# The second layer as one block of steps, fewer keys in layer 0's attention, and row sums by two fp32r passes

## The chip, the cores and the metric

The kernel is one program on all 8 cores of one Trainium2 chip. Each core computes its own slice of tokens; none sends to another. The metric is device time in microseconds of the slowest core. Engines are named as in the profile: PE (TensorE matmuls), PEld (its weight loads), DVE (VectorE), ACT (ScalarE), POOL (GpSimd), SP (SyncE, which issues the DMAs).

## What is computed

Two layers over x of 1024 tokens by 256, all in fp32. Cut to what matters:

```python
# layer 0: two attentions on the same input, combined with routed experts
a = attn_a(layernorm(x))            # 16 heads, 4 kv heads, D=128, q and k layernormed, rope, causal
b = attn_b(rmsnorm(x)) + residual   # 16 heads, 4 kv heads, D=128, rope, causal
ht = rmsnorm(b)
top2 of ht @ gate_w, softmax over the two
for e in range(8):                  # FF = 896
    out += we[:, None] * (silu(ht @ w1[e]) * (ht @ w3[e]) @ w2[e])
# layer 1: window attention and routed experts with adapters
q, k = rope(x @ wq), rope(x @ wk)   # 16 heads, 4 kv heads, DQK=128;  v: DV=16 per head
band  = (j <= i) & (j > i - 64)
front = (j < 32) & (j <= i - 64)    # every row sees its 64-key window and the first 32 keys
attn = softmax(q k^T / sqrt(128) + mask) @ v ;  y = attn @ wo
gate_up  = gate_up_proj[e] + 2 * lora_A^T lora_B^T   # rank 16; the same for the down projection
out += weight of e (top 2 of 8) * down(silu(gate) * up)      # I = 128
```

The second layer's output is x plus y times the silu of the expert sum.

## The kernel before

**Slices.** A core owns 116 tokens and computes with NS = 212 rows: the first 32 tokens of the sequence (FRONT) and 180 others (its own 116 and the 64 before them). The 180 are QT = 6 tiles of QB = 30 tokens; with the 4 heads of a kv group a tile has ROWS = 120 rows, and the front one has FROWS = 128. `SLOTS` cuts the 212 rows into 122 and 90 for the partitions, `KEYS` into 106 and 106.

**Stage 1, `layer0_attentions` (line 384 on).** NGR = 8 groups (4 kv heads of each attention) of 7 tiles, in the order 0, 1, 2, 3, front, 4, 5. Every engine walks the same steps s, each with the work that is due in it by tables of offsets. For tile s, PE makes the scores of all T = 1024 keys in two halves of 512, three fp32r products each (`split3`, lines 63 to 65: high by high, high by low, low by high), into the one bank `psS`; DVE adds the mask and finds the maximum (`masked`, L1013); ACT takes the exponential and the row's sum (`power`, L858). Two steps later PE transposes the rows in blocks of 128 keys (`turn`, L722), and ACT and DVE split them into high and low parts (`high` L866, `low` L1019). PE's `score(s)` waits until `masked(s-1)` is done. After tiles 1, 3 and 5 of a group (part q is two tiles) the values follow: 24 products over 8 blocks of keys, 240 columns wide (368 with the front tile), and the sums of the rows, which must lie along the free dimension: DVE takes the `reciprocals` (L1027, L1028), POOL multiplies the identity by them (`diagonal`, L1158, L1161), PE multiplies ones by that in fp32 (L743, L744), ACT copies it (`sums`, L873), DVE scales (`scaled`). In a step DVE's order is: low parts of heads, additions, `scaled`, `rope`, `reciprocals`, `masked`, `low`, statistics.

**Stage 2, `layer0_experts` (line 1540 on).** 56 steps (8 experts by 7 blocks): PE `up(n)` (L1613, fp32) and, LAG = 4 steps later, `down` (three fp32r products), with tanh, two multiplications, and high and low parts on ACT, DVE and POOL between. SP loads the experts' weights two steps at a time (768 KB) through a ring of 4, and after the first six also the chunks of the next layer's `w_qkv_c`.

**Stage 3, `prep_stage` (line 98 on).** Normalises x, turns it, multiplies it by the projections in 8 rounds (2 of keys, 2 of values, 4 of queries of 1024 columns) with two banks `psJ`, ropes on DVE (L263, L264) with an addition on POOL (L292), turns the heads (L207) and copies them on ACT (L234). SP loads masks, adapters (`lora`, 16 rows) and all of the second layer's expert weights in this stage.

**Stage 4, `layer1_attention_and_experts` (line 1205 on).** 28 tiles (4 groups of 7), each over all NS = 212 keys (front: 106). Per step s: PE `score(s)` (L1317, fp32, two banks), `turn(s-3)` (L1325); DVE `masked` (L1459) and `reciprocal` (L1464); ACT `power` (L1412) and `probs_out` (L1420); POOL `share` (L1534). `values` come once per three or four tiles over 360 or 488 columns (L1337). An expert every third step: `fold` multiplies its adapters in fp32 over 16 rows (L1356, L1360), DVE adds that to the weights (`add_folded`, L1471), then `up` (L1370), `gate_tanh` (L1432), `gated` (L1476, L1480), `down` (L1379), `take` (L1491). Routing (`top_of_softmax`) stands in step 4. At the end one projection of 8 products into `psU` (L1403), two last operations on DVE for each slot, and two output DMAs.

Between stages stands a barrier of all engines. A fp32 product appears in the trace as two records, each of two passes.

## Time and profile before

| | us |
|---|---|
| median of 3 runs | 632.82 (632.76 to 654.76) |
| the profiled execution | 634.25 |
| its span, slowest core (core 6) | 632.5 (the cores: 627.5 to 632.5) |
| PE, PEld busy | 545.3 (86%), 471.3 (75%) |
| DVE, ACT, POOL busy | 371.4 (59%), 310.7 (49%), 245.6 (39%) |
| mean granted clock of TensorE | 0.943 |
| DMA | 45.44 MB, mean 72 GB/s |

Busy time is the union of an engine's instructions. A matmul's record holds its latency too, so what one costs in a run of them is the distance between two starts. A granted clock of 1.00 is 2.4 GHz and 0.50 is 1.2 GHz. "Released by" is the last semaphore event before an instruction's start.

### The profile page before, as it was taken

The page shows a single profiled execution, that of the slowest core. Times are in us where ns is not written, and L with a number is a line of the kernel's source. Part 1 is how long each engine was busy: PE and PEld are TensorE (multiplying, and loading weights), DVE is VectorE, ACT ScalarE, POOL GpSimd, SP SyncE. Part 2 cuts the span into 40 slices and gives each one's busy share as a digit, 9 for nine tenths or more (in the row PEclk, how much of TensorE's full clock was granted, in tenths as well). Part 3 has the DMA queues.
Part 4 walks back from the last instruction along what each step waited for, and adds up shares of the span by engine and source line. Part 5 has one row for each costly group of instructions (what it writes and reads, how often), then busy time and mean ns, then how long its engine had stood idle before and what let it go on. Part 6 is the DMA issues. An engine that isn't in the chain of part 4 may idle for free. (4 is left out here: it accounts for less than half of the span.)

```text
span 632.5 us, 9948 instructions; the slowest of 8 cores (627.5 to 632.5 us)
## 1 busy us (share of the span) xinstructions
PE 545.3 (86%) x3300; PEld 471.3 (75%) x3300; DVE 371.4 (59%) x1015; ACT 310.7 (49%) x771; POOL 245.6 (39%) x301
## 2 busy tenths in 40 slices
PE   1768799999989889898889859999999859789994
PEld 0656788988879788786778749999999824567772
DVE  3683878656787666867766425655555444344541
ACT  2545677574775775766745403443444301224451
POOL 1122667444385584764641101232322314212330
PEclk9967899999999999999899987999999979559998
DMA  7360100200202002010010118965555072000000
GB/s 194 95 169 24 34 1 2 84 1 4 80 2 84 2 1 84 1 34 1 2 33 1 34 41 301 301 209 173 197 189 176 13 190 96 1 1 2 0 2 14
DMA packets 21921, 45.44 MB, mean 72 GB/s; under 512 B 2423, under 2 KB 14079, under 8 KB 21871
## 3 DMA queue, kind: packets, MB, share of 16 engines
q1 hardware_dynamic: 21871, 44.81, 22.7%
q8 instruction: 27, 0.44, 0.3%
q14 instruction: 23, 0.19, 0.1%
HBM read 44.59 MB, written 0.22 MB: 71 GB/s over the span
## 5 line engine op out<-in xcount | busy, mean ns | idle before, releaser
L1613 PE MATMUL e_psU<-e_xt,e_w_raw 128*128 128x212 f32 x448 | 91.2, 349 | 0.4 <-DMA e_w_raw<-in_w_experts 0.4
L1613 PEld LDWEIGHTS e_psU<-e_xt,e_w_raw 128*128 128x128 f32 x448 | 79.7, 194 | 0.7 <-DMA e_w_raw<-in_w_experts 0.5
L858 ACT ACTIVATE l_pr<-l_pr,l_nm 120x1024 f32<-120x1024 f32 (+1 forms) x56 | 58.5, 1045 | 40.0 <-DVE l_nm L1013 40.0
L866 ACT ACTIVATE l_pth<-l_psP 128x480 fp32r<-128x480 f32 (+1 forms) x104 | 51.4, 543 | 40.3 <-PE l_psP L722 39.8
L1782 POOL TENSOR_TENSOR e_gl<-e_gf,e_gh 128x212 fp32r<-128x212 f32 x56 | 35.8, 641 | 90.8 <-ACT e_gh L1671 90.8
L1019 DVE TENSOR_TENSOR l_ptl<-l_psP,l_pth 128x480 fp32r<-128x480 f32 (+1 forms) x104 | 60.7, 622 | 9.3 <-ACT l_pth L866 9.1
L63 PE MATMUL l_psS<-l_kh,l_qh 128*120 128x512 f32 (+1 forms) x104 | 44.9, 432 | 23.2 <-DVE l_nm L1013 23.2
L1013 DVE CUSTOM_DVE_ANT_0 l_pr<-l_psS,g_mask 120x1024 f32<-120x1024 f32 x48 | 58.2, 1212 | 4.7 <-PE l_psS L65 4.4
L63 PE MATMUL l_psJ<-l_wh,l_xh 128*128 128x256 f32 (+2 forms) x148 | 51.8, 350 | 7.9 <-ACT l_vraw L826 6.8
L63 PE MATMUL l_psO<-l_pth,l_vh 128*128 128x240 f32 (+1 forms) x192 | 56.0, 292 | 1.9 <-DVE l_ptl L1019 1.9
L65 PE MATMUL l_psO<-l_pth,l_vl 128*128 128x240 f32 (+1 forms) x192 | 53.8, 280 | 0.0
L64 PE MATMUL l_psO<-l_ptl,l_vh 128*128 128x240 f32 (+1 forms) x192 | 53.7, 280 | 0.0
L1665 ACT ACTIVATE e_th<-e_psU 128x212 f32<-128x212 f32 x56 | 19.4, 347 | 66.9 <-PE e_psU L1613 66.9
L722 PE MATMUL l_psP<-g_ident,l_pr 120*128 120x120 f32 x392 | 50.5, 270 | 0.0
L1161 POOL TENSOR_SCALAR l_diag<-g_ident,l_rr 120x120 f32<-120x120 f32 x48 | 27.5, 584 | 57.8 <-DVE l_rr L1028 57.8
L1705 DVE SCALAR_TENSOR_TENSOR e_th<-e_th,e_psU 128x212 f32<-128x212 f32 x56 | 20.9, 373 | 48.8 <-ACT e_th L1665 48.6
L722 PEld LDWEIGHTS l_psP<-g_ident,l_pr 120*128 120x128 f32 x392 | 44.8, 143 | 6.0 <-issue 0.2
L65 PE MATMUL l_psJ<-l_wh,l_xl 128*128 128x256 f32 (+2 forms) x148 | 47.1, 318 | 0.0
L64 PE MATMUL l_psJ<-l_wl,l_xh 128*128 128x256 f32 (+2 forms) x148 | 47.0, 317 | 0.0
L1534 POOL TENSOR_SCALAR l_pr<-l_pr,l_rr 120x212 f32<-120x212 f32 (+1 forms) x28 | 21.8, 777 | 54.5 <-DVE l_rr L1464 54.4
L63 PEld LDWEIGHTS l_psS<-l_kh,l_qh 128*120 128x120 f32 (+1 forms) x104 | 19.1, 184 | 30.1 <-issue 26.8
L64 PE MATMUL l_psS<-l_kl,l_qh 128*120 128x512 f32 (+1 forms) x104 | 40.4, 388 | 0.0
(231 smaller groups left out, 1417.1 us busy)
## 6 DMA issues: line engine op xcount, KB each, us to landing
e_w_raw<-in_w_experts SPq DMA_DIRECT2D x28, 768.0 KB, 5.3
kvc_w_raw<-in_w_experts SPq DMA_DIRECT2D x4, 768.0 KB, 11.3
c_raw<-in_w_qkv_c SPq DMA_DIRECT2D x5, 512.0 KB, 7.1
l_wraw<-in_w_qkv_b SPq DMA_DIRECT2D x4, 512.0 KB, 7.0
l_woraw<-in_w_o_b SPq DMA_DIRECT2D x4, 512.0 KB, 4.1
l_wraw<-in_w_qkv_a SPq DMA_DIRECT2D x4, 512.0 KB, 5.0
l_woraw<-in_w_o_a SPq DMA_DIRECT2D x4, 512.0 KB, 3.5
l_pr<-in_x SPq DMA_DIRECT2D x2, 512.0 KB, 3.6
```

The lines of the kernel that those rows point to most:

```text
L63: pe.matmul(out, wh, xh, start=start, stop=False)
L64: pe.matmul(out, wh, xl, start=False, stop=False)
L65: return pe.matmul(out, wl, xh, start=False, stop=stop)
L722: mm = pe.transpose(psP[f % NPB][:, j * r:(j + 1) * r], pr[0:r, s % NPR, y * P:(y + 1) * P], G["ident"][0:r, 0:r])
L858: act.activation(x, x, ACT.Exp, scale=-1.0, bias=nm[0:r, c:c + 1], accum_out=rs[0:r, s:s + 1]).then_inc(probs, 1)
L866: act.activation(split_probs(pth, s, b), bank_of(s, b), ACT.Copy).then_inc(pt_hi, 1)
L1013: dve.tensor_tensor_reduce(out=pr[0:r, s % NPR, 0:n], in0=psS[0:r, 0:n], in1=m, scale=-1.0, scalar=BIG, op0=ALU.add, op1=ALU.min, accum_ou ...
L1019: dve.tensor_tensor(split_probs(ptl, s, b), bank_of(s, b), split_probs(pth, s, b).bitcast(F32), ALU.subtract).then_inc(pt_lo, 1)
L1161: x = pool.tensor_scalar(diag[0:ROWS, c:c + ROWS], G["ident"][0:ROWS, 0:ROWS], rr[0:ROWS, f:f + 1], None, ALU.mult)
L1534: pool.tensor_scalar(x, x, rr[0:r, s:s + 1], None, ALU.mult).then_inc(shares, 1)
L1613: mm = pe.matmul(psU[n % NU][:, j * NS:(j + 1) * NS], W.raw[:, i % W.ring, c:c + P], xt[:, k, :], start=k == 0, stop=k == KT - 1)
L1782: pool.tensor_tensor(gl[:, n % G4, :], gf[:, n % G4, :], gh[:, n % G4, :].bitcast(F32), ALU.subtract).then_inc(g_lo, 1)
```

## The change

1. **Layer 0's keys.** `keys_of` gives tile x the keys that causality leaves on the last core: 896, 904, 964, 964, 1024, 1024 (front: 128, as before) in place of 1024; scores, masking, exponential and blocks follow it.
2. **Row sums.** `diag` and ones become fp32r. DVE writes the reciprocal, a rounded copy, and the rest (with drains between); POOL multiplies the identity by both in one operation for two tiles; PE makes two fp32r products in place of fp32 ones.
3. **Adapters.** Loaded during layer 0's experts to three places of a tile with 80 rows (0 to 15, 32 to 47, 64 to 79), which POOL has cleared; ACT rounds them there, DVE turns two of the three copies, each in the columns where it is wanted, into low parts. One fp32r pass over 80 rows then gives all three products of a fold. The second layer's expert weights, `wo` and masks are loaded in that stage too.
4. **The second layer.** `prep_stage` and stage 4 become one block `layer1` of 40 steps, from FIRST = -8 to 31: projections are 10 rounds of 512 columns at steps -8, -7, -6, -5, 3, 6, 10, 13, 17, 20; rounds and folds share one bank `psJ` in the order of `products`, so each waits for the one before to be read. A tile has its own keys: 62, 92, 122 (tiles 0 to 2), 32 (front), 128 (tiles 3 to 5: 96 of the window and the 32 front ones, two products). `values` are one product per tile. LAG is 2, an expert comes every fourth step, and the projection is in two halves, the first ahead of the last tiles.

The diff cut to its core:

```diff
@@ layer0_attentions
+    def needed(x):
+        return T - (QT - 1 - x) * QB
+    def keys_of(s):
+        if is_front(s):
+            return P
+        x = tiles[s][1]
+        return (NT - 1) * P if needed(x) <= (NT - 1) * P else needed(x // PT * PT + PT - 1)
...
-                for y in range(NT):
+                for y in (*range(NT - 2), NT - 1, NT - 2):
+                    skip = sum(keys_of(s - PT + 1 + j) <= y * P for j in range(PT)) * ROWS
...
-                    pe.matmul(psP[f % NPB][:, 0:FROWS], G["ones"][0:FROWS, :], diag[0:FROWS, 0:FROWS], start=True, stop=True)
-                pe.matmul(psP[f % NPB][:, FROWS:COLS], G["ones"][0:ROWS, :], diag[0:ROWS, FROWS:COLS], start=True,
-                          stop=True).then_inc(filled, 1)
+                for part in range(2):
+                    mm = pe.matmul(psP[f % NPB][:, lo:COLS], ones[:], diag[:, part, lo:COLS], start=part == 0, stop=part == 1)
...
-                dve.reciprocal(rr[0:ROWS, s - PT + 1:s + 1], rs[0:ROWS, s - PT + 1:s + 1]).then_inc(recip, 1)
+                t = slice(s - PT if with_front(q) else s - PT + 1, s + 1)
+                dve.reciprocal(rr[:, t], rs[:, t])
+                dve.drain()
+                dve.tensor_copy(rparts[:, t, 0], rr[:, t])
+                dve.drain()
+                dve.tensor_tensor(rparts[:, t, 1], rr[:, t], rparts[:, t, 0].bitcast(F32), ALU.subtract).then_inc(recip, 1)
@@ layer0_experts
+                j = i - W.ring
+                if j < 3:
+                    if j == 0:
+                        sp.wait_ge(lr_clear, 1)
+                    sp.dma_start(L["lr"][32 * j:32 * j + R1, :, :], a["lora1"].rearrange("e r n -> r e n")).then_inc(lr_in, 16)
+                elif j - 3 < len(CHUNKS):
...
+                elif j - 9 < L["W"].groups:
+                    L["W"].load(sp, j - 9)
+                elif j == 13:
+                    sp.dma_start(L["wo"][:], a["w_o_c"].rearrange("(h p) n -> p h n", p=P)).then_inc(L["wo_in"], 16)
...
+                act.activation(L["lh"][:, e, :], L["lr"][:, e, :], ACT.Copy).then_inc(lh_hi, 1)
...
+                dve.tensor_tensor(x, L["lr"][rows, e, c], x.bitcast(F32), ALU.subtract).then_inc(L["lh_lo"], 1)
...
+            pool.memset(L["lr"][:], 0.0).then_inc(lr_clear, 1)
@@ layer1
-    NSC, NPR, LAG = 2, 6, 3
-    EVERY = 3
+    NPR, LAG = 6, 2
+    EVERY, FOLD, UP, GATE, DOWN, TAKE = 4, (-8, -7), -5, -4, -3, -2
+    rounds = [("k", 0), ("k", 1)] + [(g, t) for g in range(HKV) for t in range(2)]
+    ROUND_AT = [-8, -7, -6, -5] + [PERG * g - 4 + 3 * t for g in range(1, HKV) for t in range(2)]
+    VALUES_AT, LOGITS, SHIFT, ROUTE = -4, -7, -6, -4
@@ layer1, PE
+            for s in range(FIRST, END):
+                if s in round_at:
+                    multiply(round_at[s])
...
+                if s - 2 in round_at:
+                    turn_heads(round_at[s - 2])
...
                 if 0 <= s - LAG < S_:
                     turn(s - LAG)
...
+                if 0 <= s - LAG - 1 < S_:
+                    values(s - LAG - 1)
+                if s - LAG - 2 == last_of[NHALF - 2]:
+                    project(0)
+            project(1)
@@ layer1, ACT
+            for s in range(FIRST, END):
+                if s - 2 in round_at:
+                    heads_copy(round_at[s - 2])
                 if 0 <= s - LAG < S_:
                     probs_out(s - LAG)
+                if 0 <= s < S_:
                     power(s)
...
+                if expert_at(GATE, s) is not None:
+                    gate_tanh(expert_at(GATE, s))
@@ layer1, DVE
+            for s in range(FIRST, END):
+                if 0 <= s < S_:
                     masked(s)
+                if s in round_at:
+                    rope(round_at[s])
...
+                if 0 <= s < S_:
+                    reciprocal(s)
@@ layer1, POOL
+            for s in range(FIRST, END):
+                if s in round_at:
+                    add(round_at[s])
+                if 0 <= s - 1 < S_:
+                    share(s - 1)
```

## Rows read from the trace of the kernel before

**Rows 1.** Stretches: us, busy (count) of PE, PEld, DVE, ACT, POOL, clock, DMA, GB/s.
```profile
0.00:373.00 373.00, 317.55 (x2100) 279.05 (x2100) 245.69 (x618) 222.28 (x499) 174.73 (x209) 0.97 0.14 41
373.00:509.00 136.00, 126.37 (x800) 125.16 (x800) 74.02 (x203) 51.81 (x147) 36.57 (x57) 0.96 0.56 186
509.00:544.50 35.50, 25.68 (x92) 13.18 (x93) 14.15 (x21) 6.13 (x18) 12.59 (x7) 0.84 0.45 127
544.50:616.00 71.50, 68.30 (x279) 49.56 (x280) 34.11 (x162) 26.90 (x97) 20.13 (x26) 0.84 0.00 1
```

**Rows 2.** Stretches of the second layer, for the clock; columns as in rows 1.
```profile
530.00:540.00 10.00, 7.91 (x37) 4.23 (x35) 5.62 (x5) 3.18 (x10) 5.31 (x3) 0.98 0.00 0
...
549.00:553.00 4.00, 4.00 (x17) 3.01 (x15) 1.22 (x8) 0.98 (x4) 1.10 (x2) 0.50 0.00 0
...
570.00:610.00 40.00, 40.00 (x190) 29.65 (x189) 21.21 (x89) 18.72 (x66) 13.61 (x18) 1.00 0.00 0
```

**Rows 3.** Timeline, layer 0's attention: start us, us, engine, line, operation, [idle before].
```profile
267.99 0.16 DVE L1028 RECIPROCAL l_rr<-l_rs 120x2 f32<-120x2 f32 x1
268.07 1.20 DVE L1013 CUSTOM_DVE_ANT_0 l_pr<-l_psS,g_mask 120x1024 f32<-120x1024 f32 x1
...
269.43 0.36 PE L63 MATMUL l_psS<-l_kh,l_qh 128*128 128x256 f32 x1 [1.27 <-DVE l_nm L1013]
```

**Rows 4.** Timeline of PE, end of layer 0's last values and its row sums.
```profile
365.77 0.27 PE L65 MATMUL l_psO<-l_pth,l_vl 128*128 128x240 f32 x1
...
365.88 0.39 PE L743 MATMUL l_psP<-l_diag,g_ones 128*128 128x128 f32 x2
...
366.10 0.57 PE L744 MATMUL l_psP<-l_diag,g_ones 120*128 120x240 f32 x2
```

**Rows 5.** Groups by form: count | busy us, mean ns | idle before.
```profile
L1459 DVE CUSTOM_DVE_ANT_0 l_pr<-l_psS,kvc_front 128x106 f32<-128x106 f32 x4 | 1.1, 265 | 1.8 <-PE l_psS L1317 1.8
L292 POOL TENSOR_TENSOR pc_m<-pc_m 106x512 f32<-106x512 f32 x2 | 2.5, 1266 | 8.7 <-DVE pc_m L264 8.7
L263 DVE TENSOR_TENSOR pc_m<-pc_psJ,c_tk 106x512 f32<-106x512 f32 x2 | 1.4, 692 | 6.5 <-PE pc_psJ L194 6.5
L1471 DVE SCALAR_TENSOR_TENSOR kvc_w_raw<-l_psF,kvc_w_raw 128x512 f32<-128x512 f32 x8 | 5.5, 692 | 3.8 <-PE l_psF L1356 3.1
L858 ACT ACTIVATE l_pr<-l_pr,l_nm 128x128 f32<-128x128 f32 x8 | 3.3, 409 | 0.0
L1534 POOL TENSOR_SCALAR l_pr<-l_pr,l_rr 128x106 f32<-128x106 f32 x4 | 2.2, 562 | 11.8 <-DVE l_rr L1464 11.8
```

**Rows 6.** Chain that ended last, in the routing: start us, us, what.
```profile
559.39 0.17 DVE l_g L350
...
559.62 0.18 DVE l_val L352
...
563.04 0.39 DVE l_th L1476
```

**Rows 7.** Timeline of GpSimd, start of layer 0's experts.
```profile
375.58 0.73 POOL L1779 TENSOR_TENSOR e_rstd<-e_rin,g_mhalf 128x2 f32<-128x2 f32 x1 [12.02 <-DVE e_rin L1735]
...
388.89 0.64 POOL L1782 TENSOR_TENSOR e_gl<-e_gf,e_gh 128x212 fp32r<-128x212 f32 x1 [12.58 <-ACT e_gh L1671]
```

**Rows 8.** Timeline of PE, first products of the second layer.
```profile
512.86 3.70 PE L194 MATMUL pc_psJ<-c_raw,kvc_xf 128*106 128x512 f32 x8 [0.26 <-ACT kvc_xf L239]
```

**Rows 9.** Chain that ended last, one cycle of the second layer's steps.
```profile
602.94 0.36 PE l_psS L1317 x2
...
603.51 1.06 PE l_psF L1356 x4
604.57 1.63 PE l_psU L1370 x8
...
608.14 0.87 PE l_psY L1379 x4
```

**Rows 10.** Chain that ended last, its last projection.
```profile
621.38 3.73 PE l_psU L1403 x16
```

**Rows 11.** Timeline of DVE, its last operation.
```profile
626.45 0.42 DVE L1525 TENSOR_TENSOR l_sg<-l_sg,g_x 90x256 f32<-90x256 f32 x1
```

More of the change, by code:

```diff
@@ L1245, in rows_of, with is_late, keys_of, window_start @@
         return FROWS if is_front(s) else ROWS
-    def main(y):
-        return FROWS + y * HALF
-    with Scope(nc, name) as S:
-        pr = S.sb("pr", [P, NPR, NS])
-        pt = S.sb("pt", [P, 2, PW])
+    def is_late(s):
+        return not is_front(s) and tiles[s][1] >= HQ
+    def keys_of(s):
+        return FRONT if is_front(s) else P if is_late(s) else FRONT + (tiles[s][1] + 1) * QB
+    def window_start(i):
+        return FRONT + (i + 1) * QB - LATE
+    def columns_of(s):
+        if is_front(s):
+            return slice(0, FROWS)
+        c = FROWS + (tiles[s][1] % HQ) * ROWS
+        return slice(c, c + ROWS)
@@ new lines, in value_set, with rows_in_round, round_needed @@
+    def value_set(s):
+        return tiles[s][1] - HQ + 1 if is_late(s) else 0
+    def rows_in_round(r):
+        kind, t = rounds[r]
+        return KEYS[t][1] if kind == "k" else SLOTS[t][1]
+    def round_needed(s):
+        g, i = tiles[s]
+        return 3 + 2 * g + (1 if is_late(s) else 0)
+    fills, products = [], [("fold", 0)]
+    for s in range(FIRST, END):
+        if s - 2 in round_at:
+            fills.append(("heads", round_at[s - 2]))
+        if 0 <= s - LAG < S_:
+            fills.append(("probs", s - LAG))
+        if s in round_at:
+            products.append(("round", round_at[s]))
+        for part in range(2):
+            e = expert_at(FOLD[part], s)
+            if e is not None and (e or part):
+                products.append(("fold", 2 * e + part))
@@ L1309, in _, with turn_x, multiply @@
         def _(pe):
+            def turn_x(t):
+                n = SLOTS[t][1]
+                pe.wait_ge(normed, t + 1)
+                for k in range(KT):
+                    mm = pe.transpose(x_bank(t)[:, k * P:k * P + n], xs[0:n, t, k * P:(k + 1) * P], G["ident"][0:n, 0:n])
+                mm.then_inc(x_turned, 1)
+            def multiply(r):
+                kind, t = rounds[r]
+                n, c = rows_in_round(r), 0 if kind == "k" else 2 + kind
+                o = KEYS[t][0] if kind == "k" else SLOTS[t][0]
+                pe.wait_ge(C["in"], 16 * (c + 1))
+                pe.wait_ge(x_out, NX)
+                wait_product_bank(pe, product_no["round", r])
+                for k in range(KT):
+                    mm = pe.matmul(psJ[0:n, 0:GW], xf[:, k, o:o + n], C["raw"][:, k, CHUNKS[c]], start=k == 0, stop=k == KT - 1)
+                mm.then_inc(product, 1)
@@ L1511, in _ @@
                     gated(expert_at(GATE, s))
+                for part in range(2):
+                    e = expert_at(FOLD[part], s)
+                    if e is not None and (e or part):
+                        add_folded(e, part)
                 if expert_at(TAKE, s) is not None:
                     take(expert_at(TAKE, s))
[L1514 to L1516 removed]
+                if 0 <= s < S_:
+                    reciprocal(s)
             for t, (_, n) in enumerate(SLOTS):
```

607 lines of the change are left out of this document (285 added, 322 removed).

## The prediction

> **What bounds the kernel now.** I read the table of stretches first, with its granted clock, then the list of waits by releaser, the groups of instructions by form, and last the timeline and the chain of waits where two engines take turns. The profiled execution took 634.25 us with a span of 632.5 us on its slowest core; the median of the unprofiled runs, 632.82 us, lies 1.4 us below that execution's time. I make the sum in the span and take the saving off the median.
>
> The span has four parts [rows 1]: attention of layer 0 to 373 us (PE busy 317.6 us), experts of layer 0 to 509 us (PE busy in all but 10 us), the second layer's preparation to 544.5 us (PE busy 25.7 of 35.5 us), and its attention and experts from there. So the second layer costs 509 to 632.5 us, 123.5 us. In it the clock matters: PE is busy all of 549 to 553 us at a granted clock of 0.50, half speed, and all of 570 to 610 us at 1.00 [rows 2].
>
> In layer 0's attention PE is not simply the bound. Scores have one bank, so the next tile's scores wait until DVE has masked the last. The timeline of one tile shows it: a reciprocal, the masking 0.08 us behind it, then PE starting scores after 1.27 us of idleness, released by DVE's maximum [rows 3]. A group has 7 tiles, and `reciprocals` stands ahead of `masked` at positions 1, 3 and 5 of them. Of the 23 such tiles that have scores after them, 20 are followed by these within 0.16 us of the maximum as in this row, so DVE is the later one there; after the other positions it is mostly PE. Anything put ahead of `masked` there is paid in full; PE work is paid only in the other four intervals.
>
> **Part 1: fewer keys in layer 0.** By `needed`, tiles 0 to 5 keep 896, 904, 964, 964, 1024 and 1024 keys; 368 columns go per group. A product of 240 fp32r columns follows the last by 0.11 us [rows 4], 0.46 ns a column. Masking: 1.20 us for 1024 against 0.27 us for 106 [rows 3, 5], about 1.0 ns a column. Where PE sets the pace, tile 0 gives 3 x 128 x 0.46 ns = 0.16 us and one transposition (a pass of 128 columns, 0.11 us in rows 4), tile 2 another 0.08 us; where DVE does, tile 1 gives 0.12 us and tile 3 0.06 us. The shorter product of the last key block (120 columns) has no row; between no gain and 0.05 us each, I take none. The last group, without projections beside it, gains scores and masking both: some 0.8 us. Sum: 7 x 0.5 + 0.8 = 4.3 us gained.
>
> **Part 2: row sums.** Before, the front's 128 fp32 columns took two records, 0.22 us (365.88 to 366.10), so 240 columns take 0.42 us [rows 4]. Two fp32r products over 240 columns make 0.22 us, over 368 0.33 us. PE gains 0.2 us, twice, and 0.3 us once a group, all in intervals where PE sets the pace: 0.7 us x 8 = 5.5 us. DVE pays: one reciprocal becomes reciprocal, drain, copy, drain, subtraction. Two small operations with a drain between start 0.23 us apart [rows 6], against 0.08 us from the reciprocal to the masking [rows 3]: about 0.45 us more, three times a group, straight ahead of the masking: 24 x 0.45 = 10.8 us, 10 us after the reciprocal that falls away in the tile with the front. Its bounds are 0.2 and 0.6 us each, 5 to 14 us. GpSimd's diagonals change little (one wider operation for two); their sums are asked for some 3 us after they end, so half a us later is covered. Parts 1 and 2 together: -4.3 - 5.5 + 10 = +0.2 us, from -6 to +6; call it 0.
>
> **Part 3: the experts of layer 0 as cover.** Three adapter loads, four weight groups, `wo` and eight small mask loads join SP's queue there; ScalarE gets 8 roundings of 896 columns (0.9 us each), DVE 32 small subtractions (12 us together at its rate per column). PE is busy throughout, DVE 74.0 and ScalarE 51.8 of 136 us [rows 1], and `down` runs 4 steps behind `up`, so all of it is covered; uncovered DVE's part alone would be 12 us. DMA runs at a share of 0.56 there and the second layer's four groups come beside layer 0's for some 17 us; a load has three groups, 12 us, of reserve. One thing can be late: GpSimd clears `lr`, 7,168 elements a row, before its first subtraction, which began at 388.89 us; it is free from 376.3 us on [rows 7]. Its two-input operation takes 1.27 us for 512 [rows 5], 2.5 ns each, so 18 us at most and 5 us of delay; at 1 ns, nothing. I take 0.5 us. The Trainium skill (GPSIMD Engine Reference, Elementwise: side-by-side cycle accounting) has 1.03 cycles an element for bodies with few operations, by which I estimate 6 us and no delay; the sum would be 0.5 us less.
>
> **Part 4: the second layer's three stretches.** *Until the first scores.* Before: 35.5 us. After, start and turned x stand as they were: the first product started 3.9 us into the stage, and its eight records in 3.70 us, of which four have 512 columns, tell of half clock [rows 8]: 3.4 us for the first product, 1.7 us for one at full clock. Now one bank takes products and folds in turn, so each of the four rounds waits for the rope of the last: product 1.7 us, then two DVE operations of 0.69 us [rows 5], a fold and its addition between. That puts the last rope at 19.5 us. DVE then does the routing, which took 3.65 us from its second drain, 559.39 us, to the gate at 563.04 us [rows 6] and an estimated 0.2 us before, gate 0.75, two additions of 0.69 [rows 5] and an estimated 0.4 us, and PE `down(0)`, `up(1)` 2.3 us: the first scores at 27.5 us. Gain 8 us. Masks, adapters and weights have been there since the stage before.
>
> *The 28 tiles.* Before: 70.7 us (544.5 to 615.2), PE-bound; one cycle shows its prices [rows 9]: scores 0.36, folding 1.06 (the other part some 0.6), up 1.63, down 0.87 us. After, PE's work is: scores 16 x 0.2 + 24 x 0.2 = 8 us (a late tile needs two products, each bound by its 120 loaded columns), turns 2.9, values 28 x 0.21 = 5.9, six rounds of 1.7 + 0.4 = 12.6, folds at one pass 2, ups 8.5 to 9.8, downs 6, first half of the projection 1.9 us: 48 us. That is not what it will take, since with LAG 2 the ring between engines closes. ScalarE's order puts `probs_out(s-2)` ahead of `power(s)`: transposition 0.3, copy 0.3, exp 0.41 + 0.2, reciprocal 0.16, share 0.56 us [rows 5] and hand-overs I estimate at 0.4 make 2.2 us per two steps. In the step with a gate, DVE has the tanh's wait, 0.36 + 0.37, and the addition of 0.69 us ahead of `reciprocal`: +1.75 us; with `take` +0.4. Four steps: 2.2 + 2.2 + 1.75 + 0.4 = 6.6 us, against 5.0 us of PE work. Seven times: 46 us. Each round adds more: product 1.7, scores and masking 0.8, rope 1.4, GpSimd's addition 1.27, and only then the share of the tile before, 0.56: 5.9 us with the hand-overs where 2.2 to 4 stood, of which I count 3.5: 21 us. Together 67 us to a 29th tile, 65.5 us to the start of the last. Bounds: 50 us (the ring is wholly filled) and 73 us (every round 4.5 us). Gain 5 us.
>
> *The tail.* Before, 17.2 us from the last scores: the last projection alone took 3.73 us, and 5.6 us followed the last DVE operation, which ended at 626.87 us [rows 10, 11]. Now half the projection and one finish come earlier, and the last tile is one of 128 keys: 0.35 + 0.6 + 0.2 + 0.6 + 0.4 + 0.4 + 0.3 + 0.5, projection 1.9, finish 0.85: 5.5 us, and 5.6 us as before. 11.1 us; gain 6.1 us.
>
> *Clock.* From 509 to 616 us the mean clock was 0.84 [rows 1]: 16% of 107 us, or 34 us at half clock, at most 17 us lost, and all that is within the before figures. After, PE is busy about 14 of the first 27 us and 48 of 66 after that. At 79% busy (530 to 540 us) the clock stood at 0.98 [rows 2]. I allow 3 us for rounds and ups at half clock.
>
> Second layer: -8 - 5 - 6.1 + 3 = -16.1 us. With 0 and +0.5: span 632.5 to 617, time 632.8 - 15.6 = 617 us.
>
> **Rivals.** *A, stalls are filled (tiles near PE's work).* ScalarE and DVE wait less than I add because hand-overs overlap. For it: 68.3 of 71.5 us were PE-busy before [rows 1], so the old order had no ring. Against it: GpSimd's 1.27 us stands ahead of `share` in one queue. At 56 us for the tiles, time 607 us; at the bounds of parts 1 and 2 as well, 601 us. *B, the saving is only the tail's and the start's.* Rounds cost 4.5 us, the reciprocals 0.6 us each: tiles 71.5, layer 0 +4: 627 us. *C, slower: the clock.* PE now waits every 1 to 2 us. If it stays at half clock through the tiles, its 48 us become 96 us and the start grows by 8 us: 617 + 28 + 8 - 3 = 650 us. It uses up the whole saving once half clock costs 16 us, that is, held for 32 us or more of PE's work. For it: 549 to 553 us, at half clock though busy 4.00 of 4.00 us. Against: the clock was 0.98 again at 530 to 540 us, in the dense products, and six rounds of dense products are spread through the tiles. The Trainium skill (TensorE: Matmul & The Clock Gate, HAM oscillation) says that waits between bursts can hold a kernel alternating between the two rates, which speaks against this change; no row here shows such an alternation within a stage. *D, the weights are not there:* if the extra loads delay layer 0's experts or come late, up to 5 us: 622 us.
>
> **Numbers.** Mine 0.45, A 0.2, B 0.2, C 0.07, D 0.08. What can be told from no change is about 2%, 12.7 us: below 620.2 or above 645.5 us. Mine spans 610 to 624 us, and some three quarters of it lies below 620.2; with A and a little of D: faster 0.6. B and the rest: same 0.33, slower 0.07. The range of 8 in 10 reaches from A's 602 us to B's far side, 630 us.
>
> **What would show it.** Right: in layer 0, 0.45 us more from the reciprocal to the masking, PE idle more before the scores behind it, and PE's busy time there less by 8 us or more; first scores of the second layer 27 to 28 us after its start; PE idle behind GpSimd's share after each round; no wait for weights. Wrong: PE idle under 5 us in the tiles (A); DVE's three small operations under 0.3 us together; a granted clock of 0.50 over 30 us of the second layer (C); PE idle on weights in layer 0's experts (D).

## The result and the profile after

| | before | after |
|---|---|---|
| median | 632.9 us (10 runs) | 674.3 us (9 runs) |
| ratio | | 1.065, interval 1.063 to 1.068 |
| span, slowest core (core 6 in both) | 632.5 us | 673.7 us (the cores: 657.1 to 673.7) |
| mean granted clock, that core | 0.943 | 0.913 |
| PE busy | 545.3 us | 547.3 us |

The change made the kernel slower by 41 us, 6.5%, where I forecast 617 us. The stretches, cut where those of [rows 1] are (columns: stretch, its us, busy us with counts of PE, PEld, DVE, ACT and POOL, granted clock, DMA share, GB/s):

```profile
0.00:381.70 381.70, 317.52 (x2076) 280.50 (x2076) 248.59 (x660) 218.53 (x499) 171.56 (x185) 0.96 0.15 40
381.70:529.30 147.60, 128.40 (x800) 126.01 (x800) 92.44 (x235) 57.83 (x155) 43.66 (x58) 0.94 0.70 207
529.30:566.10 36.80, 24.75 (x87) 15.21 (x88) 15.76 (x59) 3.99 (x12) 6.29 (x6) 0.69 0.00 0
566.10:673.70 107.60, 76.63 (x323) 58.60 (x321) 36.36 (x142) 27.80 (x114) 22.27 (x34) 0.79 0.01 3
```

The last line of [rows 1] ends at 616 us. The kernel before from its first scores to its end, to set beside the last line here:

```profile
544.50:632.50 88.00, 75.74 (x308) 53.91 (x308) 37.56 (x173) 30.51 (x107) 21.76 (x28) 0.85 0.01 3
```

Against [rows 1]: attention of layer 0 8.7 us longer, its experts 11.6, the second layer until its first scores 1.3, and from there to the end 19.6. PE's busy time has hardly changed in any line (from the first scores to the end 76.6 us, where 75.7 stood); what has changed is how long it waits, and the clock of the last two lines, 0.69 where 0.84 stood and 0.79 where 0.85 stood.

*Attention of layer 0.* The same place in a group as in [rows 3], all engines, lines left out:

```profile
226.28 0.16 DVE L856 RECIPROCAL l_rr<-l_rs 128x2 f32<-128x2 f32 x1
226.51 0.17 DVE L858 CAST l_rparts<-l_rr 128x2 fp32r<-128x2 f32 x1
226.76 0.16 DVE L860 TENSOR_TENSOR l_rparts<-l_rr,l_rparts 128x2 fp32r<-128x2 f32 x1
226.90 1.16 DVE L843 CUSTOM_DVE_ANT_0 l_pr<-l_psS,g_mask 120x964 f32<-120x964 f32 x1
...
228.22 0.48 PE L65 MATMUL l_psS<-l_kh,l_qh 128*128 128x256 f32 x1 [1.83 <-DVE l_nm L843]
```
```profile
224.00:228.20 4.20, 2.39 (x21) 2.18 (x20) 3.98 (x12) 2.66 (x8) 2.89 (x5) 1.00 0.00 0
228.40:231.60 3.20, 3.20 (x16) 3.18 (x17) 1.72 (x5) 3.20 (x8) 2.09 (x2) 0.50 0.00 0
```

From the reciprocal to the masking 0.62 us, where 0.08 stood; PE's gap 1.83 us, where 1.27 stood. And right behind that gap the granted clock is 0.50 for some 3.4 us: PE is busy all of 228.4 to 231.6 us, at half speed. Core 6 does not show all of it in the 8.7 us: from the first masking to the last it took 14.3 us longer than before, but ahead of the first masking, where the change does next to nothing, it stood 3.4 us at half clock, and 17.1 us before. That is luck of this core, some 5 us.

*The start of layer 0's experts.* The timeline of DVE, POOL and PE there:

```profile
385.16 6.39 DVE L1806 TENSOR_SCALAR e_xs<-g_x,e_rstd 122x256 f32<-122x256 f32 x2 [0.82 <-POOL e_rstd L1849]
```
```profile
385.08 6.07 POOL L1850 MEMSET c_lr<- 80x7168 f32 x1
```
```profile
391.35 0.97 PE L1685 MATMUL e_psU<-g_ident,e_xs 122*128 122x122 f32 x4 [10.48 <-DVE e_xs L1806]
...
419.30 0.47 PE L65 MATMUL e_psY<-e_whi,e_gh 128*122 128x256 f32 x1 [3.82 <-POOL e_gl L1853]
```

VectorE's normalising of x, 0.61 us for both tiles before, takes 6.39 us and ends with GpSimd's clearing. Later PE stands for 3.8 and 0.9 us; the releaser named is GpSimd, but the list of waits for 384 to 440 us shows what was late behind it:

```profile
ACT e_whi L1710 <- DMA e_w_raw<-in_w_experts: 19.1, 5, 6.7
```

(us in total, times, longest): ScalarE waits up to 6.7 us for a group of layer 0's own weights, and its rounding of the gate's output is queued behind that wait.

*The second layer.* The waits of PE from 566 to 661 us (us in total, times, longest), then the whole stretch, and the clock of seven stretches at its start, columns as above:

```profile
PE l_psJ L1296 <- DVE c_w_raw L1472: 7.6, 4, 2.5
...
PE l_psP L1267 <- POOL l_pr L1563: 5.6, 3, 2.6
PE l_psJ L1227 <- DVE c_w_raw L1472: 5.1, 2, 3.0
...
PE l_psJ L1296 <- DVE l_m L1449: 3.1, 2, 1.6
```
```profile
566.10:660.90 94.80, 70.85 (x297) 54.61 (x295) 33.09 (x132) 24.68 (x104) 21.07 (x32) 0.77 0.00 1
...
566.00:570.00 4.00, 2.03 (x12) 1.60 (x12) 2.31 (x10) 1.13 (x5) 0.47 (x1) 0.93 0.00 0
570.00:573.00 3.00, 3.00 (x8) 1.82 (x7) 1.15 (x5) 0.64 (x3) 0.51 (x1) 0.50 0.00 0
573.00:580.00 7.00, 5.19 (x32) 3.87 (x31) 2.93 (x10) 2.09 (x9) 2.18 (x3) 0.99 0.01 4
580.00:583.00 3.00, 2.76 (x9) 2.21 (x10) 1.04 (x6) 0.65 (x3) 0.60 (x1) 0.50 0.01 3
583.00:590.00 7.00, 4.39 (x21) 2.91 (x21) 2.63 (x10) 1.80 (x8) 2.42 (x3) 0.98 0.00 1
590.00:593.50 3.50, 3.50 (x19) 3.47 (x17) 0.27 (x3) 0.87 (x3) 0.45 (x1) 0.51 0.00 0
593.50:604.00 10.50, 6.41 (x32) 4.73 (x32) 4.81 (x18) 2.79 (x13) 3.04 (x5) 0.99 0.00 0
```

The larger waits are not in the ring that I had drawn, whose link is GpSimd's share (L1563), but for the product bank `psJ`: folds (L1296) and rounds (L1227) wait for DVE's addition (L1472). And the clock alternates between its two levels; each of the three falls shown lies in a gap of PE of 1.5 to 2.6 us or within 1.3 us behind one. Of the 94.8 us from first to last masking it stands at half for 44.4.

So the 94.8 us are made up of 24.0 us without a record of PE and 70.8 us with one, of which 41.6 ran at half clock. At full clock these would be 20.8 us, so the work is 50 us and the clock costs 21.

From here on "tiles" means this stretch of the second layer, from its first masking to its last. Idle is what PE's records leave free in it, and half is the time at a granted clock of 0.50; both are added up from the trace of one core. In the first four experiments whole dies of the chip often ran at a lower clock (the kernel before took 657.3 us beside them), so of those I read stretches of undisturbed cores and the time of an undisturbed execution where there was one.

### The profile page after: what moved, and what is told of

The parts are those of the page before. It is cut to its first block and busy times, and to the rows that moved or that the text cites. A ratio compares the mean times of both kernels' runs of the same rounds, so it can differ in the third digit from the quotient of the medians.

```text
span 673.7 us, 10080 instructions; the slowest of 8 cores (657.1 to 673.7 us)
## 1 busy us (share of the span) xinstructions
PE 547.3 (81%) x3284; PEld 480.3 (71%) x3284; DVE 393.1 (58%) x1096; ACT 308.2 (46%) x780; POOL 243.8 (36%) x283
## 5 line engine op out<-in xcount | busy, mean ns | idle before, releaser
L688 ACT ACTIVATE l_pr<-l_pr,l_nm 120x964 f32<-120x964 f32 (+4 forms) x56 | 56.1, 1001 | 50.8 <-DVE l_nm L843 50.6
L65 PE MATMUL l_psS<-l_kh,l_qh 128*120 128x512 f32 (+4 forms) x104 | 45.0, 433 | 31.6 <-DVE l_nm L843 31.6
L696 ACT ACTIVATE l_pth<-l_psP 128x480 fp32r<-128x480 f32 (+2 forms) x104 | 50.5, 535 | 39.1 <-PE l_psP L546 39.0
L849 DVE TENSOR_TENSOR l_ptl<-l_psP,l_pth 128x480 fp32r<-128x480 f32 (+2 forms) x104 | 59.8, 613 | 10.9 <-ACT l_pth L696 10.7
L843 DVE CUSTOM_DVE_ANT_0 l_pr<-l_psS,g_mask 120x964 f32<-120x964 f32 (+3 forms) x48 | 55.5, 1156 | 3.9 <-PE l_psS L67 3.9
L546 PE MATMUL l_psP<-g_ident,l_pr 120*128 120x120 f32 (+3 forms) x384 | 52.8, 282 | 0.0
L546 PEld LDWEIGHTS l_psP<-g_ident,l_pr 120*128 120x128 f32 (+3 forms) x384 | 46.0, 148 | 3.7 <-issue 0.2
L65 PE MATMUL e_psY<-e_whi,e_gh 128*122 128x256 f32 x112 | 39.5, 353 | 5.0 <-POOL e_gl L1853 5.0
L65 PEld LDWEIGHTS l_psO<-l_pth,l_vh 128*128 128x128 f32 x192 | 38.9, 203 | 4.9 <-DVE l_ptl L849 2.6
L67 PE MATMUL l_psS<-l_kh,l_ql 128*120 128x512 f32 (+4 forms) x104 | 40.5, 390 | 0.0
## 6 DMA issues: line engine op xcount, KB each, us to landing
c_lr<-in_lora SPq DMA_DIRECT2D x3, 448.0 KB, 16.6
```

The costliest lines, as they stand in the source:

```text
L65: pe.matmul(out, wh, xh, start=start, stop=False)
L67: return pe.matmul(out, wl, xh, start=False, stop=stop)
L546: mm = pe.transpose(psP[f % NPB][0:n, j * r:(j + 1) * r], pr[0:r, s % NPR, y * P:y * P + n], G["ident"][0:r, 0:r])
L688: act.activation(x, x, ACT.Exp, scale=-1.0, bias=nm[0:r, c:c + 1], accum_out=rs[0:r, s:s + 1]).then_inc(probs, 1)
L696: act.activation(split_probs(pth, s, b), bank_of(s, b), ACT.Copy).then_inc(pt_hi, 1)
L843: dve.tensor_tensor_reduce(out=pr[0:r, s % NPR, 0:n], in0=psS[0:r, 0:n], in1=m, scale=-1.0, scalar=BIG, op0=ALU.add, op1=ALU.min, accum_ou ...
```

## Experiments

**One part alone in layer 0.** `e1_keys` is the kernel before with `keys_of` and what follows from it; `e2_sums` is the kernel before with this in `reciprocals`, the wider diagonals and the two products:

```diff
-                dve.reciprocal(rr[0:ROWS, s - PT + 1:s + 1], rs[0:ROWS, s - PT + 1:s + 1]).then_inc(recip, 1)
+                dve.reciprocal(rr[:, t], rs[:, t])
+                dve.drain()
+                dve.tensor_copy(rparts[:, t, 0], rr[:, t])
+                dve.drain()
+                dve.tensor_tensor(rparts[:, t, 1], rr[:, t], rparts[:, t, 0].bitcast(F32), ALU.subtract).then_inc(recip, 1)
```

`e3_sums_behind` is `e2_sums` with

```diff
-                if s - LAG in ends:
-                    reciprocals(ends[s - LAG])
                 if 0 <= s < S_ and s % TILES not in MASK_FIRST:
                     masked(s)
+                if s - LAG in ends:
+                    reciprocals(ends[s - LAG])
```

> The kernel before with part 1 of the change alone: a tile of layer 0's attention looks at the 896 to 1024 keys that it needs. Theory (the attention's 9 us come from the row sums and from the clock): fewer keys gain what I summed, 3 to 5 us, so 628 to 630 us, and the half-clock stretches of the attention stay as they were. Rival (the short last key block and the new order of the value products cost time): 635 us or more.

> The kernel before with part 2 of the change alone: the reciprocals are split into two rounded parts (reciprocal, drain, copy, drain, subtraction) ahead of the masking, and two fp32r products sum them. Theory: each of some 24 maskings comes 0.55 us later, TensorE's gap ahead of the scores grows from 1.26 to 1.83 us, and after it the granted clock falls to one half for 3.4 us in some groups; together 10 to 14 us more: 643 to 647 us, with half-clock stretches inside groups 3 to 6. Rival (the row sums cost what they gain, and the keys are the cause): 631 to 636 us.

> As e2_sums, with the reciprocals moved from ahead of the masking to right behind it in VectorE's order. Theory (it is the place ahead of the masking that costs, not the products or GpSimd's wider diagonals): the masking comes earlier than in the kernel before, TensorE's gap falls under 1.2 us, no half-clock stretches within the groups; 625 to 632 us. Rival (the two-part sums themselves or the diagonals, which now come 1.2 us later, are late for the values' row sums): as e2_sums or slower.

From the first to the last masking of the attention, taken from the timeline of each core, with the time at half clock within it:

| | us | at half clock |
|---|---|---|
| before, 8 cores | 299.9 to 300.8 | 6.8 to 10.2 |
| e1_keys, 8 cores | 296.9 to 299.6 | 3.4 to 13.7 |
| e2_sums, 8 cores | 309.6 to 314.4 | 13.7 to 23.9 |
| after, 8 cores | 306.9 to 314.3 | 13.7 to 27.3 |
| e3_sums_behind, 4 cores | 306.0 to 306.6 | 10.2 to 13.7 |

The keys gain about 3 us, the row sums cost 10 to 14, and together they make about the kernel after. One execution of all eight cores took 632.0 us for `e1_keys` and 647.6 us for `e2_sums`, both a little above what was expected. What the row sums cost can be taken apart. On core 1 of `e2_sums` (309.6 us) PE has no record for 34.9 us, where 25.2 stood on core 6 before: 9.7 us, the whole difference. Its busy time is 274.7 us in both, because 6.9 us more at half clock cost 3.4 us, which is what the fp32r products save. The cores of `e2_sums` differ only by the clock: 10 us more at half clock go with 4.8 us more of time. Its gap ahead of the scores is as it is after, one row of PE:

```profile
219.43 0.47 PE L63 MATMUL l_psS<-l_kh,l_qh 128*120 128x512 f32 x1 [1.78 <-DVE l_nm L1018]
```

`e3_sums_behind` gave about half of it back (306.2 us on average, where `e2_sums` has 312.0 and the kernel before 300.3), and it was a miss: it still has 10 to 14 us at half clock, and its four cores took 631 to 641 us in all, where 625 to 632 was expected. Its timeline says why. The gap ahead of the scores has indeed shrunk, but another has opened two steps on. Rows of PE, then of GpSimd:

```profile
211.74 0.47 PE L63 MATMUL l_psS<-l_kh,l_qh 128*120 128x512 f32 x1 [1.15 <-DVE l_nm L1018]
218.63 0.66 PE L697 MATMUL l_psP<-g_ident,l_m 128*128 128x128 f32 x4 [1.24 <-POOL l_m L1145]
```
```profile
212.82 0.99 POOL L1172 TENSOR_TENSOR l_diag<-g_ident,l_rparts 128x480 fp32r<-128x480 f32 x1
214.61 0.23 POOL L1131 TENSOR_SCALAR l_hs<-l_hmv 122x4 f32<-122x4 f32 x1 [0.81 <-DVE l_hmv L967]
```

The transposition of the turned heads (L697) waits 1.24 us for GpSimd, at a place where PE's gap was 0.39 us before and 0.86 after. GpSimd's work for the heads, which ends in that addition (L1145), begins at L1131, and this is not held by the diagonals ahead of it in the queue: they are done, and GpSimd stands for 0.81 us until VectorE's statistics of the heads (`l_hmv`, L967) come. These stand at the end of VectorE's step, behind the copy, the subtraction and the drains wherever one puts those. All six such waits of PE on this core (0.7 to 1.25 us) look like this; PE waits 5.8 us in all for that addition, where 1.6 stood before. So it is VectorE's queue as a whole that has become too long, not only its part ahead of the masking.

**GpSimd's clearing.** `x_clear` is the kernel after with

```diff
+            pool.wait_ge(normed, 2)
             pool.memset(L["lr"][:], 0.0).then_inc(lr_clear, 1)
```

> The changed kernel with GpSimd's clearing of lr (80x7168, 6.07 us) held back until VectorE has normalised the stage's two tiles of x. Theory (GpSimd and VectorE exclude each other: VectorE's operation from SBUF to SBUF, 0.61 us before, took 6.39 us and ended with the clearing): that operation is back at 0.6 us, TensorE's first product of layer 0's experts comes 5 us earlier, 26.0 us from the last masking of the attention to the first up become 20.6, and the clearing, if anything, holds back a rounding's remainder that is not yet needed; 668 to 670 us in place of 674. Rival (VectorE's operation is long for another reason, or the stall only moves to the next SBUF operation): 672 to 675 us.

670.2 us, 1.057 of the kernel before (1.050 to 1.063; the kernel after has 1.065, 1.063 to 1.068, so the two times alone hardly tell them apart, but the trace does). DVE and POOL of its slowest core:

```profile
388.94 0.61 DVE L1806 TENSOR_SCALAR e_xs<-g_x,e_rstd 122x256 f32<-122x256 f32 x2 [0.82 <-POOL e_rstd L1849]
```
```profile
389.62 6.07 POOL L1851 MEMSET c_lr<- 80x7168 f32 x1 [0.71 <-DVE e_xs L1806]
```

From the last masking to the first transposition 20.2 us in place of 26.0. VectorE's operation waits the clearing out: 0.61 us alone, 6.39 us beside the clearing, which itself takes 6.07 us either way. The Trainium skill (SBUF — State Buffer, Who interferes with whom) has this as an exclusive lock: the two engines share a pair of SBUF ports, a `tensor_scalar` may take it in a fast mode, and whoever comes second is blocked for the whole instruction of the first; by that rule, the trace agrees. The clearing's price was near the 6 us that I had as an estimate; my step failed on whom it holds. Only 4 of the 5.8 us arrived at the end, because PE's gaps on weights grew, to 3.3 and 4.4 us on one core; PE's idle time in the stage, 4.3 to 6.2 us by core in the kernel after, is 5.9 to 8.4 here.

**The adapters' loads.** `x_loads` moves the three loads from the first freed groups to groups 11, 13 and 15 (roundings later to match). `x_split` is `x_clear` with them cut into twelve, the chunks of `w_qkv_c` beside them instead of behind, the second layer's weights behind them, and the roundings later to match:

```diff
-                if j < 3:
-                    sp.dma_start(L["lr"][32 * j:32 * j + R1, :, :], a["lora1"].rearrange("e r n -> r e n")).then_inc(lr_in, 16)
+                if j < 12:
+                    pair, copy = divmod(j, 3)
+                    es = slice(2 * pair, 2 * pair + 2)
+                    sp.dma_start(L["lr"][32 * copy:32 * copy + R1, es, :], a["lora1"][es].rearrange("e r n -> r e n")).then_inc(lr_in, 16)
```

> The changed kernel with the three loads of the adapters at the end of the row of extra loads (behind the groups 11, 13 and 15 freed instead of 0, 1 and 2) and their rounding later to match. Theory (these loads fill 16 partitions each and took 16.6 us from issue to landing, beside layer 0's weights, so that a group of those came late and TensorE stood for 3.8, 0.9 and 0.3 us in layer 0's experts): the gaps at the stage's start go, the stage is 4 to 6 us shorter, with its clock; 668 to 671 us. Rival (the amount of data, not these loads, makes a group late): the gap moves to another place and the time stays at 672 to 676 us.

> The changed kernel with the clearing held back (x_clear) and the adapters' three loads cut into twelve, one behind each of the first twelve groups of weights, the second layer's weights behind them. Theory (a load of 16 partitions and 448 KB holds the groups queued behind it back by more than their reserve, wherever it stands; a quarter of it does not): TensorE's gaps on weights (8.4 us with x_clear, 5.5 with x_loads) go, the experts' TensorE work takes 128 to 130 us, and the time is 663 to 666 us. Rival (the data as a whole are too much for the stage): gaps of 5 us or more remain, 668 to 672 us.

`x_loads` was a miss in time: 675.0 us, as its rival had said. The gaps at the start are gone, but PE stands elsewhere, just behind the loads, which were issued at 443 to 464 us; one core:

```profile
457.81 0.38 PE L65 MATMUL e_psY<-e_whi,e_gh 128*122 128x256 f32 x1 [1.96 <-POOL e_gl L1855]
473.23 0.38 PE L65 MATMUL e_psY<-e_whi,e_gh 128*122 128x256 f32 x1 [0.68 <-POOL e_gl L1855]
```

The stall moved with them. `x_split` took 662.6 us (1.047, 1.045 to 1.049), 7.6 us less than `x_clear`, with the same bytes. From the first `up` of the stage to the last `down` PE is idle for 1.2 us on one core and for nothing on the others, and the stretch takes 122.5 to 124.6 us, as in the kernel before (122.7 to 123.2; the kernel after: 126.5 to 130.2). The DMA issues of the stage's first 58 us, after and in `x_split` (KB each, median us from issue to landing):

```profile
e_w_raw<-in_w_experts SPq DMA_DIRECT2D x12, 768.0 KB, 8.6
...
c_lr<-in_lora SPq DMA_DIRECT2D x3, 448.0 KB, 16.6
```
```profile
e_w_raw<-in_w_experts SPq DMA_DIRECT2D x16, 768.0 KB, 7.9
...
c_lr<-in_lora SPq DMA_DIRECT2D x12, 112.0 KB, 8.2
```

And stretches of both, the kernel after twice and then core 0 of `x_split` (the last two columns are DMA share and GB/s):

```profile
404.00:424.00 20.00, 16.18 (x95) 15.53 (x94) 8.56 (x36) 4.32 (x13) 4.11 (x6) 0.91 1.04 170
424.00:440.00 16.00, 14.84 (x95) 14.19 (x94) 9.16 (x22) 9.07 (x23) 5.58 (x8) 1.00 0.97 316
```
```profile
398.00:428.00 30.00, 30.00 (x199) 30.00 (x198) 17.90 (x58) 12.15 (x34) 8.82 (x14) 1.00 1.00 298
```

A load of 448 KB into 16 partitions took twice as long as one of 768 KB into 128 (waiting behind others included), and what is queued behind it was late. While the three were under way the DMA engines were as busy as ever and moved 170 GB/s, where 316 stood right after. The Trainium skill (SBUF — State Buffer, Door 1: The DMA port swizzle) says that bandwidth goes with the ports that the partitions reach, and that 16 partitions reach 4 of 16; the direction agrees. So it is neither the place of these loads nor the stage's bytes, but 448 KB at once into 16 partitions: twelve loads of 112 KB into the same partitions, with wide ones between, left 298 GB/s. No run loads the adapters into 128 partitions, so what the narrow shape costs by itself is not shown.

**The second layer's ring and its product bank.** All three start from the kernel after. `x_lag3` has `NPR, LAG = 6, 3`; `x_fold` has the edit below in DVE's order; `x_lag3_fold` has both.

```diff
-                if expert_at(GATE, s) is not None:
-                    gated(expert_at(GATE, s))
                 for part in range(2):
                     e = expert_at(FOLD[part], s)
                     if e is not None and (e or part):
                         add_folded(e, part)
+                if expert_at(GATE, s) is not None:
+                    gated(expert_at(GATE, s))
```

> The changed kernel with LAG 3 instead of 2 in the second layer: a tile's probabilities are transposed three steps behind its scores. Theory (the ring scores, masking, exponential, reciprocal, share, transposition, copy closes at LAG 2 and leaves TensorE gaps of 1.5 to 3 us, after each of which the clock falls to one half): the gaps behind GpSimd's share (5.6 us in 3 places) go and some of the half-clock time with them; 674 falls to 655 to 665 us. Rival (the one product bank decides: rounds and folds wait for VectorE to read the last one): 672 to 676 us.

> The changed kernel (LAG 2) with VectorE's addition of a folded adapter ahead of the gate, and nothing else. LAG 3 alone brought the tiles from 88 to 95 us down to 75 to 80, both together to 64.8. Theory (the two waits, for the share and for the product bank, are in series): alone it gives about as much as it gave on top of LAG 3, 10 to 12 us: tiles 78 to 84 us, 661 to 665 us. Rival (with LAG 2 the ring through GpSimd's share decides anyway): under 4 us, 670 us or more.

> As x_lag3 (LAG 3 in the second layer; its tiles took 75 to 80 us on its undisturbed cores), and VectorE adds a folded adapter ahead of the gate's two operations instead of behind them. Theory (of the idle time that LAG 3 leaves, 18.5 us, some 12 us are waits of folds and rounds for VectorE to read the one product bank, and that read stands behind the wait for ScalarE's tanh): these waits fall by half and the tiles to 66 to 73 us. Rival (the addition ahead of the gate delays down and up by as much as it gives): 75 to 80 us as with LAG 3 alone.

| | time, us | tiles, us | PE idle | half clock |
|---|---|---|---|---|
| before (core 6) | 632.9 | 70.1 | 3.2 | 21.2 |
| after (cores 7, 6) | 674.3 | 88.0, 94.8 | 24.5, 24.0 | 27.3, 44.4 |
| x_lag3 (core 7) | not comparable | 76.9 | 18.6 | 18.8 |
| x_fold (cores 0, 5) | 660.1 | 74.7, 78.8 | 16.6, 15.7 | 14.0, 27.3 |
| x_lag3_fold (core 0) | 646.0 | 64.9 | 11.2 | 6.8 |

All eight cores of `x_fold` lie between 74.0 and 78.8 us, those of `x_lag3_fold` at 64.8 to 65.0. `x_fold` removes a little more than I expected (78 to 84 us) and so do both together (66 to 73). The two edits change no operation and take 30 us out of the tiles of the slowest core, 23 out of those of core 7; the whole is then 1.017 of the kernel before (1.010 to 1.023). In `x_lag3` no wait for the share is left among PE's; the product bank's stay:

```profile
PE l_psJ L1296 <- DVE c_w_raw L1472: 7.0, 4, 2.1
PE l_psJ L1227 <- DVE c_w_raw L1472: 4.9, 2, 2.5
```

In `x_fold` it is the other way round:

```profile
PE l_psP L1267 <- POOL l_pr L1563: 6.5, 5, 2.6
...
PE l_psJ L1227 <- DVE c_w_raw L1472: 1.2, 2, 0.6
PE l_psJ L1296 <- DVE c_w_raw L1472: 1.0, 2, 0.7
```

So there were two waits that add up (of PE's idle time LAG 3 takes 6 us, the order 8, both together 13), and DVE's read of the bank stood behind the gate, which waits for ScalarE's tanh, which waits for `up`. Of the 30 us, 13 are PE's idle time and most of the rest is clock: 37.6 us less at half clock. PE's work at full clock is 50 us in the kernel after and in `x_lag3_fold` alike.

**The clock by itself.** Both kernels are the kernel after with products added ahead of PE's waits in the second layer, whose results nobody reads. In `x_warm` (102 products of 24 columns):

```diff
+                for _ in range(n):
+                    pe.matmul(psO[:, COLS:512], G["ident"][:], xf[:, 0, 0:512 - COLS], start=True, stop=True)
```

In `x_wide` (20 products of 512 columns, four fewer than its expectation says):

```diff
+                for _ in range(n):
+                    pe.matmul(psY[:], G["ident"][:], C["raw"][:, 0, CHUNKS[2]], start=True, stop=True)
```

> The changed kernel with some 100 products added that nobody reads (24 columns each, into a free corner of the values' bank), in the second layer ahead of TensorE's waits: 5 before each second fold and before the transposition behind a round, 7 before each round. They add nothing but work. Theory (the tiles' 94.8 us are 73 us of work and waits plus some 20 us of half clock, which follows gaps of 1.5 to 3 us): with the gaps filled the clock stays at full speed for most of the tiles, and the tiles take 78 to 88 us in spite of 10 us and more of added work: 660 to 670 us. Rival (the ring between the engines sets the pace, and the clock only stretches work that would have waited): tiles 95 to 105 us, 675 to 685 us.

> The changed kernel with 24 products of 512 columns that nobody reads (about 0.85 us each at full clock, 20 us in all) into the experts' output bank, two ahead of each second fold and of each of four rounds. x_warm added as much work in products of 24 columns: TensorE was then busy for 90 of 100 us and the granted clock was still 0.58 to 0.78 in 60 of them. Theory (the clock follows the columns that flow, not the busy time of the records): here the tiles run at 0.9 and more, with at most 15 us at half clock, and take 85 to 97 us. Rival (the clock falls with each wait for another engine, whatever lies between): 38 to 48 us at half clock as in x_warm, tiles 103 to 110 us.

`x_warm` went as its rival said: 687.7 us (1.084, 1.076 to 1.092), tiles 106.9 us with PE idle for 10.8 and 48.3 at half clock. `x_wide` took 666.8 us (1.052, 1.049 to 1.054): tiles 82.5 us, idle 12.5, 3.4 at half clock. It does more work than the kernel after and is 7.5 us faster. One stretch each of `x_warm`, `x_wide` and, for comparison, `x_lag3_fold`:

```profile
580.00:600.00 20.00, 19.14 (x78) 15.52 (x77) 4.66 (x17) 3.74 (x16) 3.15 (x5) 0.58 0.01 2
```
```profile
600.00:640.00 40.00, 33.73 (x159) 21.77 (x158) 14.64 (x54) 10.79 (x47) 10.81 (x15) 1.00 0.00 0
```
```profile
570.00:590.00 20.00, 16.76 (x93) 11.98 (x92) 10.98 (x40) 6.78 (x29) 6.49 (x10) 1.00 0.01 2
```

PE busy for 96% of a stretch with a clock of 0.58, and for 84% with a clock of 1.00: its busy share doesn't tell the clock. Narrow products in the gaps did not keep it up, wide ones did. Nor is a gap needed: in `x_warm` the clock stands at half from 579.9 us on for 17 us, in which PE is busy for 16.9, and no gap of the 10 us ahead is over 0.5 us. The gaps of the kernel after are where its clock fell; what the clock answers to in them stays open. Put the other way: with the waits nearly halved by work of no use and the clock at full, the tiles still take 82 us, so at least 12 of the kernel after's 94.8 are clock alone.

**The version that follows.** `best` is the kernel after with layer 0's row sums as they were, and the edits of `x_clear`, `x_split` and `x_lag3_fold`.

> The changed kernel with five edits: layer 0's row sums as they were before (its fewer keys stay), the clearing of lr held back as in x_clear, the adapters' three loads cut into twelve of two experts each, LAG 3, and VectorE's addition ahead of the gate. Theory (the parts add up): against the kernel before, attention -3.8 us (e1_keys), the second layer's tiles -5.3 (64.8 against 70.1 us), its end -4.2, its start -0.5, layer 0's experts 0 to +6: 619 to 626 us against 633. Rival (layer 0's experts keep all of their 6 us more and the clock falls elsewhere): 629 to 635 us.

621.7 us (620.4 to 623.2), against 633.5 on the same chip: 0.982 (0.980 to 0.984), 1.8% less, a little under the 2% that I had called the least to be told from no change. Its slowest core, where 373, 136, 35.5 and 88 us stood in the kernel before:

```profile
0.00:366.50 366.50, 314.14 (x2092) 277.45 (x2092) 239.51 (x616) 218.12 (x499) 175.35 (x209) 0.97 0.15 42
366.50:504.00 137.50, 126.64 (x802) 124.83 (x800) 87.46 (x237) 58.65 (x155) 44.39 (x58) 0.96 0.71 222
504.00:540.00 36.00, 24.74 (x84) 14.61 (x85) 15.75 (x59) 4.00 (x12) 6.28 (x6) 0.69 0.00 1
540.00:618.90 78.90, 60.78 (x325) 46.20 (x324) 36.45 (x142) 27.46 (x114) 22.25 (x34) 0.93 0.01 4
```

So the block of the second layer does gain, 9 us from its first scores to the end, once its order is mended; its start gains nothing (36.0 us for 35.5). The row sums do not gain, and were left out.

## Why the prediction was wrong, step by step

Two steps failed above all. The term for the clock, 3 us for the whole change, rested on one stretch (0.98 at 79% busy, [rows 2]): PE's work at half clock costs 21 us in the tiles of core 6 alone and 9 us more than before in its attention. And the waits of the tiles were put into the ring through GpSimd's share, with nothing for the one product bank that rounds and folds share; these waits and the order that makes them are what `x_fold` takes out.

- *Part 1, keys: 4.3 us gained.* Measured 3 us between the maskings (1 to 4 by core). Right in kind.
- *Part 2, row sums: -5.5 and +10 us.* The place and the delay were right: 0.54 us for each masking, where I had 0.45, and 9.7 us more of idle PE for my 10. The gain was over-sized, 3.4 us for 5.5. "Call it 0" failed on what the sum did not hold: the clock can fall to half behind a longer gap, for 3.4 us each time in groups 3 to 5 of core 6. The row sums cost 10 to 14 us in place of 4.5. I had added a cost in idle time and priced it as idle time only. The sign that I had named, PE's busy time in layer 0's attention less by 8 us, did not come: 317.5 us in both kernels, the work at full clock less by 5 us and the clock taking it back.
- *Part 3: 0.5 us.* 11.6 us. The doubt was laid at the wrong consumer: I asked whether the clearing would be done before GpSimd's own next operation (it was, that came at 402.4 us), not who else is held while it runs. And "a load has three groups, 12 us, of reserve" took the added loads to be like the others; three of them land in 16.6 us. This was rival D, priced at up to 5 us; it cost 12, some 5 for the clearing and 7 for the loads with their clock.
- *Part 4, until the first scores: 27.5 us.* 36.8 us. The terms as I wrote them add up to 28.2. The first three rounds all ran at half clock (3.72, 3.31 and 3.50 us), where I had put only the first: 3.7 us. `up(1)` took 3.03 us at half clock, and the routing 4.7 us for 3.85. The rest I put down to the hand-overs between round, rope, fold and round; no run tests it.
- *The tiles: 65.5 us.* 88 to 95 us. I had 48 us of work of PE and 17.5 of waits; core 6 has 50 us of work, 24.0 of waits and 21 of clock. The work was right. That the waits are only 6.5 us off is luck, since most of them are others than mine: 5.6 us behind the share, but 12.7 us for VectorE's addition to read the one product bank and 4.7 for the rope to read it. I had written that products and folds take turns on that bank and costed each engine's list of a step, taking the longest, but the lists cross: PE's fold waits for DVE's addition, which stood behind the tanh of the same step. (The ring's terms also add up to 2.33 us, not 2.2, which makes 48 us of my 46.) `x_lag3_fold` shortens both waits and arrives at 64.9 us: 50.5 of work, 11.2 of waits, 3.2 of clock. That this lies near my 65.5 is chance, as its waits are not the ones that I summed.
- *The tail: 11.1 us.* 13.4 us from the last scores, where 17.2 stood: 3.8 us gained, not 6.1. Its terms add up to 6.1 us and not to the 5.5 that I wrote, so 11.7 was the forecast of my own rows.
- *Clock: 3 us.* In the tiles of the slowest core 44.4 us at half clock. Rival C had the mechanism, its rows (busy 4.00 of 4.00 us at 0.50) and a price of 650 us (its 28 us should be 96 - 65.5, some 30), and I gave it 0.07 because no row showed an alternation within a stage. [rows 2] could not show it: in that stage PE had hardly any gaps. Its chance should have come from the gaps that I predicted myself, one or two in each four steps, 17.5 us in all. The Trainium skill (TensorE: Matmul & The Clock Gate, HAM oscillation), which I had named there, spoke against the change, and the trace now agrees: seven stretches in a row at 0.93, 0.50, 0.99, 0.50, 0.98, 0.51, 0.99. The waits of its own case are for DMA; here waits of 1.5 to 2.6 us between engines went with it.

On core 6 the misses are 8.7 us (attention), 11.1 (layer 0's experts), 9.3 (until the first scores), 28.7 (tiles, from first scores to last) and 2.3 (tail), less the 3 us allowed for the clock: 57.1 us, against 674.3 - 617 = 57.3 us.

## What to carry to other kernels

Work that moves from a dense stage into many small steps has to be priced twice, once for each wait and once for the clock; beside gaps of 1.5 to 3 us stood, again and again, stretches at half speed. For every bank that two kinds of product share, write down what stands ahead of the reader in the reader's queue: moving one addition ahead of one gate was worth 14 us. A large operation put into an engine's idle time is free only if it holds no other engine while it runs. Small operations added to a full queue delay all that stands behind them, so moving them within a step is half a remedy. And a load's bytes do not tell its cost: few partitions at once held up what was queued behind, the same bytes in pieces did not.

## What was not expected of the hardware

- A `memset` of GpSimd, 80x7168, held a `tensor_scalar` of VectorE between SBUF tiles for its whole 6.07 us (0.61 us alone).
- TensorE with records over 96% of a stretch at a mean clock of 0.58 (products of 24 columns between the others), and 1.00 at 84% with products of 512 columns; adding 20 products that nobody reads made the kernel 7.5 us faster.
- A load of 448 KB into 16 partitions took 16.6 us to land, beside 8.6 us for one of 768 KB into 128, and TensorE's stalls moved when it was moved. While three of them were under way the DMA engines were as busy as ever at 170 GB/s, where 316 stood right after; cut into twelve, the same bytes left 298 GB/s.
